# Reordering the opening of a cross-attention and eight-expert feed-forward kernel: probability sums in their own PSUM bank, output bias by TensorE, weight bounds in one turn, rows by GpSimd

**Trace summary.** The page is one execution under the profiler, slowest core; times in us unless marked ns, Lnnn a source line. Parts: engine busy times, 40 slices in busy tenths (PEclk is TensorE's granted clock), DMA queues, the critical chain, the costliest instruction groups (busy, mean ns, idle before and its releaser), DMA issues.

```text
span 338.0 us, 5459 instructions
## 1 busy us (share of the span) xinstructions
PE 321.6 (95%) x1838; PEld 167.0 (49%) x1838; DVE 225.8 (67%) x402; ACT 238.6 (71%) x439; POOL 194.3 (57%) x219
## 2 busy tenths in 40 slices
PE   7899779998999999999999999999999999999995
PEld 7677434444454345554544444454545444444464
DVE  6977898978877656666859678877664443343334
ACT  4878586699867766697855766787865765665664
POOL 6251387564754774776456764554565765556563
PEclk9979999999999999999999999999999999999999
DMA  3993100000001000000001000000000000000000
GB/s 107 351 354 110 40 8 2 0 0 2 2 11 30 19 2 8 23 3 0 2 13 44 4 3 31 0 3 0 2 1 3 0 0 31 2 0 0 4 0 31
DMA packets 14880, 10.51 MB, mean 31 GB/s; under 512 B 3842, under 2 KB 12804, under 8 KB 14852
## 3 DMA queue, kind: packets, MB, share of 16 engines
q1 hardware_dynamic: 14194, 10.13, 10.0%
q10 hardware_dynamic: 658, 0.04, 0.1%
HBM read 7.74 MB, written 1.05 MB: 26 GB/s over the span
## 4 chain that ended last, share of the span: by engine, by line
PE 70%; DVE 11%; ACT 8%; issue 6%; POOL 4%; POOLq 0%; DVEq 0%; ACTq 0%
PE ps L1175 19%; PE ps L1172 19%; PE ps L1169 19%; PE ps L1051 3%; PE ps L1042 2%; POOL hl L427 2%; ACT hh L613 2%; PE ps L1028 2%; DVE nmax L742 2%; DVE h L903 2%; DVE w L785 2%; PE ps L982 1%; DVE r_sum L758 1%; ACT w L550 1%; POOL rstd L365 1%
## 5 line engine op out<-in xcount | busy, mean ns | idle before, releaser
L427 POOL TENSOR_TENSOR hl<-h,hh 128x512 f16<-128x512 f32 (+1 forms) x131 | 149.3, 1143 | 112.3 <-ACT hh L613 112.1
L903 DVE SCALAR_TENSOR_TENSOR h<-ps,fac,sg 128x512 f32<-128x512 f32 (+1 forms) x81 | 58.4, 722 | 62.4 <-ACT sg L604 61.6
L1172 PE MATMUL ps<-xh,w 128*128 128x512 f16 (+1 forms) x264 | 98.4, 373 | 1.3 <-DVE w L785 1.2
L1169 PE MATMUL ps<-xh,w 128*128 128x512 f16 (+1 forms) x264 | 98.4, 373 | 0.9 <-ACT xh L547 0.5
L1175 PE MATMUL ps<-xl,w 128*128 128x512 f16 (+1 forms) x264 | 98.4, 373 | 0.0
L604 ACT ACTIVATE sg<-ps,fac 128x512 f32<-128x512 f32 (+1 forms) x81 | 53.8, 664 | 44.6 <-PE ps L1175 44.5
L613 ACT CAST hh<-h 128x512 f16<-128x512 f32 (+1 forms) x132 | 79.0, 598 | 4.3 <-DVE h L903 2.8
L1175 PE MATMUL ps<-hl,w 128*128 128x512 f16 (+1 forms) x132 | 49.2, 373 | 1.7 <-POOL hl L427 1.7
L906 DVE SCALAR_TENSOR_TENSOR gated<-sg,ps 128x512 f32<-128x512 f32 x51 | 34.9, 684 | 22.1 <-ACT sg L606 21.6
L1172 PE MATMUL ps<-hh,w 128*128 128x512 f16 (+1 forms) x132 | 49.1, 372 | 0.3 <-DVE w L785 0.3
L1169 PE MATMUL ps<-hh,w 128*128 128x512 f16 (+1 forms) x132 | 49.2, 373 | 0.1
(11 more groups left out here) (164 smaller groups left out, 321.1 us busy)
## 6 DMA issues: line engine op xcount, KB each, us to landing
w<-in_L_ffn_Wg SPq DMA_DIRECT2D x4, 512.0 KB, 7.9
w<-in_L_ffn_Wu SPq DMA_DIRECT2D x4, 512.0 KB, 8.5
w<-in_L_ffn_Wd SPq DMA_DIRECT2D x4, 512.0 KB, 9.2
x_sb<-in_x SPq DMA_DIRECT2D x3, 256.0 KB, 9.2
q_op<-q_hi SPq DMA_DIRECT2D x24, 32.0 KB, 1.9
out_rows<-y_sb SPq DMA_DIRECT2D x3, 256.0 KB, 2.1
q_op<-q_lo SPq DMA_DIRECT2D x12, 32.0 KB, 1.9
k_op<-k_rows SPq DMA_DIRECT2D x24, 8.0 KB
```

What stands on the lines that cost most here:

```text
L427: pool.tensor_tensor(hl[i % 4][:, cols], h32[:, i % 4, cols], hh[i % 4][:, cols], ALU.subtract).then_inc(s_hl, 1)
L903: nc.vector.scalar_tensor_tensor(out=h32[:, i % 4, cols], in0=ps[:, 2 + u % 2, cols], scalar=fac[:, 1:2], in1=sg[i % 2][:, cols], op0=ALU. ...
L1169: nc.tensor.matmul(dst, w16[:, m, e, cols], hi, start=start, stop=False)
L1172: nc.tensor.matmul(dst, w16[:, 3 + m, e, cols], hi, start=False, stop=False)
```

**Old kernel.**

- median of 3 runs: 339.11 us (338.88 to 339.21)
- the profiled execution's own time: 339.85 us
- its span: 338.0 us
- TensorE busy: 321.6 us (95%)
- VectorE busy: 225.8 us (67%)
- ScalarE busy: 238.6 us (71%)
- GpSimd busy: 194.3 us (57%)
- mean granted TensorE clock: 0.995 of full speed

**Task.**

```python
# x (8,256,128), ctx (8,64,64); 16 heads of 8; 8 experts, hidden 128, ffn 512
x = x + attn(layernorm(x), ctx, ctx)      # q = xn @ Wq + bq; k, v = ctx @ Wk + bk, ctx @ Wv + bv
                                          # softmax(q k^T / sqrt(8)) v, then @ Wo + bo
h = layernorm(x).reshape(-1, 128)
x = x + sum(silu(h @ Wg[e]) * (h @ Wu[e]) @ Wd[e] for e in range(8))
```

**Change tried.** For chunk 0, the sums of probabilities are products of their own into bank 0 and the values follow in another loop; the reciprocal waits for the sums alone. The Gram products and all weight bounds are in bank 6, the squares for the input bounds in bank 5. The output bias of chunk 0 is added by a one-row product on TensorE, no longer by GpSimd. The bound of the down weights is computed together with those of gate and up. The normalised rows of batch 1 and of chunk 1 come from GpSimd, where VectorE and ScalarE made them. Transposes and queries of chunk 1 move behind the first units of the feed-forward part. The query bias is requested in part after the context's copies. The transfers of the weights have another order, and the attention of chunk 1 starts one unit later. The diff, with context and the lists of semaphores cut:

```diff
...
-        SH0_BANK = ((6, 0, 6, 0), (1, 2, 1, 2))
-        KEY_BANK = SH_BANK
-        GRAM_BANK = 5
+        SH0_BANK = ((0, 7, 0, 7), (1, 2, 3, 1))
+        ONES0_BANK, SQ_BANK, GRAM_BANK = 0, 5, 6
+        KEY_BANK = (SC_BANK, SH_BANK, SH_BANK)
...
-        XT_BANK = (None, 1, SH_BANK, SH_BANK)
-        QC_BANK = (None, 1, SH_BANK, SH_BANK)
+        XT_BANK = (None, 4, SH_BANK, SH_BANK)
+        QC_BANK = (None, SH_BANK, SH_BANK, SH_BANK)
...
-        OFF = ((3, 8),) + ((1, 7),) * (NC - 1)
+        OFF = ((4, 9),) + ((1, 7),) * (NC - 1)
...
         def _(sp):
-            def weights(e):
-                for m in range(3):
+            def weights(e, order):
+                for m in order:
...
-            weights(0)
-            weights(2)
+            weights(0, (2, 0, 1))
+            weights(2, (2, 0, 1))
...
-                weights(e)
+                weights(e, (0, 1))
+            for e in range(4, E, 2):
+                weights(e, (2,))
...
-            pool.memset(k_rows16[96:P, :, :, :], A_TOP).then_inc(s_krow, 1)
+            pool.wait_ge(s_krow, 1)
+            pool.memset(v32[:, :, :, :], 0.0).then_inc(s_vz, 1)
+            pool.memset(nmax_parts[:, :, :, :], 0.0).then_inc(s_np, 1)
+            pool.memset(v_ones_all2[:, :], 0.0).then_inc(s_vone, 1)
+            for j in range(2):
+                for a in range(2):
+                    pool.wait_ge(s_vone, 2 * j + a + 1)
+                    pool.memset(v_ones_all2[LK * j:LK * j + LK, 32 * a + DH * j:32 * a + DH * j + DH], 1.0).then_inc(s_vone, 1)
...
             def add_bo(c):
-                if c == 0:
+                if c == 1:
...
-                pool.wait_ge(s_xn, 4 * c + 4)
+                pool.wait_ge(s_xn, 4 * c + T)
...
-            def second_shift():
-                pool.tensor_scalar(minus1[:, :], mv[:, 4:8, 0], -1.0, None, ALU.mult).then_inc(s_ms1, 1)
-                pool.wait_ge(s_ms1, 1)
-                pool.wait_ge(s_rstd, 3)
-                pool.tensor_tensor(shift1[:, :], minus1[:, :], rstd[:, 4:8], ALU.mult).then_inc(s_sh1, 1)
-            def clear():
-                pool.memset(v32[:, :, :, :], 0.0).then_inc(s_vz, 1)
+            def first_norm_rows(b):
+                pool.wait_ge(s_rstd, b + 1)
+                for t in range(T * b, T * b + T):
+                    pool.tensor_scalar(xn[:, t, :], x_sb[:, t, :], mv[:, t, 0:1], rstd[:, t:t + 1], ALU.subtract, ALU.mult).then_inc(s_xn, 1)
...
-            pool.wait_ge(s_krow, 2)
-            clear()
+            pool.wait_ge(s_vone, 5)
...
-            pool.memset(nmax_parts[:, :, :, :], 0.0).then_inc(s_np, 1)
-            pool.memset(v_ones_all2[:, :], 0.0).then_inc(s_vone, 1)
-            pool.wait_ge(s_vone, 1)
-            for j in range(2):
-                for a in range(2):
-                    pool.wait_ge(s_vone, 2 * j + a + 1)
-                    pool.memset(v_ones_all2[LK * j:LK * j + LK, 32 * a + DH * j:32 * a + DH * j + DH], 1.0).then_inc(s_vone, 1)
-            pool.wait_ge(s_vone, 5)
+            first_norm_rows(1)
...
-            add_bo(0)
+            pool.wait_ge(s_kop[1], 2)
+            pool.memset(k_rows16[96:P, :, :, :], A_TOP).then_inc(s_krow, 1)
+            pool.wait_ge(s_krow, 2)
...
+            root2(0)
...
-            second_shift()
-            root2(0)
+            for t in range(2):
+                norm_rows(1, t)
...
+            for t in range(2, 4):
+                norm_rows(1, t)
...
-            for b in range(CB, 2 * CB):
-                for h in range(2):
-                    key_operand(b, h)
+            for h in range(2):
+                key_operand(2, h)
...
-                    if c == 0 and k == 5:
+                    if c == 0 and k in (4, 6):
+                        key_operand(3, k // 2 - 2)
+                    if c == 0 and k == 15:
...
         def _(act):
-            for a in range(3):
-                act.dma_start(bq_op[32 * a:32 * a + 32, :], bq.rearrange("(r d) -> d r", r=R), allow_slow_non_contiguous=True).then_inc(s_bq, 16)
-            act.dma_start(bq_sb[:, :], bq.rearrange("(d a) -> d a", a=1)).then_inc(s_bq, 16)
...
+            def query_bias(a):
+                act.dma_start(bq_op[32 * a:32 * a + 32, :], bq.rearrange("(r d) -> d r", r=R), allow_slow_non_contiguous=True).then_inc(s_bq, 16)
+            for a in range(2):
+                query_bias(a)
...
+            query_bias(2)
+            act.dma_start(bq_sb[:, :], bq.rearrange("(d a) -> d a", a=1)).then_inc(s_bq, 16)
...
             def squares(n, src, rows, scratch):
-            act.wait_ge(s_sums0, 1)
-            act.wait_ge(s_ctx, 16)
-            squares(0, ctx_sb.rearrange("p n d -> p (n d)"), P, gated[1][:, 0:KT_TILES * DC])
-            squares(3, wq_sb[:, :], P, gated[1][:, KT_TILES * DC:KT_TILES * DC + D])
...
             def down_squares(n, scratch):
-            def second_rows(t):
-                if t == 0:
-                    act.wait_ge(s_sh1, 1)
-                    act.wait_ge(s_xnT_ps, 2)
-                nc.scalar.activation(xn[:, t, :], x_sb[:, 4 + t, :], ACT.Identity, scale=rstd[:, 4 + t:5 + t], bias=shift1[:, t:t + 1]).then_inc(s_xn, 1)
...
+            act.wait_ge(s_sums0, 1)
+            squares(3, wq_sb[:, :], P, gated[1][:, KT_TILES * DC:KT_TILES * DC + D])
...
-            nc.scalar.activation(sums[:, 4:5], bq_sb[:, :], ACT.Square).then_inc(s_sq, 1)
-            act.wait_ge(s_wk, 32)
-            squares(1, wk_sb[:, :], DC + 1, gated[0][0:DC + 1, 0:D])
...
-            down_squares(0, prob[:, 0:2, :])
+            act.wait_ge(s_ctx, 16)
+            squares(0, ctx_sb.rearrange("p n d -> p (n d)"), P, gated[1][:, 0:KT_TILES * DC])
+            act.wait_ge(s_wk, 32)
+            squares(1, wk_sb[:, :], DC + 1, gated[0][0:DC + 1, 0:D])
+            nc.scalar.activation(sums[:, 4:5], bq_sb[:, :], ACT.Square).then_inc(s_sq, 1)
...
+            down_squares(0, prob[:, 0:2, :])
...
-            down_squares(1, prob2[:, 0:2, :])
...
-            for t in range(4):
-                second_rows(t)
+            act.wait_ge(s_o_ps, 1)
+            down_squares(1, prob[:, 0:2, :])
+            down_squares(2, prob[:, 2:4, :])
...
-            act.wait_ge(s_o_ps, 1)
-            down_squares(2, prob[:, 0:2, :])
-            rows_T(1)
-            down_squares(3, prob[:, 2:4, :])
-            act.wait_ge(s_scaled, 3)
-            query_high(1)
...
+            down_squares(3, prob[:, 0:2, :])
...
             def y_out(c):
-                if c == 0:
-                    act.wait_ge(s_fac, 1)
...
+                    if i == 0:
+                        rows_T(1)
+                        weight_high(2, 0)
...
-                        act.wait_ge(s_ws, 2)
-                        weight_high(2, 0)
-                    if i == 2:
+                        act.wait_ge(s_scaled, 3)
+                        query_high(1)
+                    if i == 3:
...
-                    if i == 3:
+                    if i == 5:
...
+                        act.wait_ge(s_fac, 1)
...
             def first_norm_rows(b):
-                    nc.vector.tensor_scalar(xn[:, t, :], x_sb[:, t, :], mv[:, t, 0:1], rstd[:, t:t + 1], ALU.subtract, ALU.mult).then_inc(s_xn, 1)
+                    nc.vector.tensor_scalar(xn[:, t, :], x_sb[:, t, :], mv[:, t, 0:1], rstd[:, t:t + 1], ALU.subtract, ALU.mult).then_inc(s_xn0, 1)
...
             def key_parts(n):
-                    keys = ps[:, KEY_BANK, :].rearrange("p (b r k) -> p b r k", b=CB, r=R)
+                    keys = ps[:, KEY_BANK[n], :].rearrange("p (b r k) -> p b r k", b=CB, r=R)
...
-                    keys = ps[:, KEY_BANK, :].rearrange("p (b r k) -> p b r k", r=2, k=LK)
+                    keys = ps[:, KEY_BANK[n], :].rearrange("p (b r k) -> p b r k", r=2, k=LK)
...
+            def first_sums_inverse(b):
+                dve.wait_ge(s_os_ps, b + 1)
+                dve.wait_ge(s_wo_ps, b)
+                nc.vector.reciprocal(r_sum[:, :], ps[:, ONES0_BANK, 0:LQ]).then_inc(s_rs, 1)
+            def first_norm_out(b):
+                dve.wait_ge(s_o_ps, b + 1)
+                dve.wait_ge(s_rs, b + 1)
+                nc.vector.tensor_tensor(oT[:, :], ps[:, O_BANK[b], 0:LQ], r_sum[:, :], ALU.mult).then_inc(s_o, 1)
...
             def residual(b):
-                if b % CB == 0:
-                    dve.wait_ge(s_xbo, b // CB + 1)
+                if b >= CB and b % CB == 0:
+                    dve.wait_ge(s_xbo, b // CB)
...
             def bounds_squared():
-                nc.vector.tensor_scalar(bound2[:, :], ps[:, SH0_BANK[0][0], 0:4], 1e-24, 1e24, ALU.max, ALU.min).then_inc(s_bd, 1)
+                nc.vector.tensor_scalar(bound2[:, :], ps[:, SQ_BANK, 0:4], 1e-24, 1e24, ALU.max, ALU.min).then_inc(s_bd, 1)
...
-            first_norm_rows(1)
...
-            bounds_squared()
...
+            first_sums_inverse(0)
+            first_norm_out(0)
+            bounds_squared()
...
-            norm_stats(4, 8, s_x[2])
-            norm_out(0)
...
+            norm_stats(4, 8, s_x[2])
...
```

(186 more changed lines are left out.)

**Effect.** New time over old: 1.0416, so slower.

The changed kernel takes 352.84 us (median of 4 runs, 351.59 to 355.20) where the kernel before took 339.00: ratio 1.0416, 95% interval 1.035 to 1.0482. It is about 14 us slower. All runs of the changed kernel lie 12 us or more above those of before; they differ among themselves by 1%, and so does their mean granted clock (0.963 to 0.976).

A forecast was written before the change was run, and what follows sets the result against it. TensorE is busy nearly everywhere, but fed by VectorE up to about 66 us. Terms -0.6 + 0.6 + 1.2 - 0.8 - 0.4 + 0.3 = +0.3 us gave 339.4 us, range 337.3 to 341.5.

The forecast's parts named there:

- late query bias: Start of the kernel: query bias requested some 3 us later, arriving near 11 us, after the scores want it; 0.6 us lost.
- earlier context copies: Start of the kernel: gain from the earlier context copy, counted together with the hidden tile at 0.4 us.
- first expert product: Start of the feed-forward part, at 37.21 us before: put about 1.2 us later through the longer weight path.
- new work: Weight path: down bound joins the chain, four small products where one took 0.28 us; about 0.8 us more.
- The row path's gain: Batch 1's reciprocal: starts some 2 us sooner with sums alone first, but row statistics stand ahead; 0.6 us gain kept.
- TensorE takes in the queries in its idle time: Feed-forward part: chunk 1's transposes and 1.10 us of queries mostly fill TensorE's idle time; 0.3 us not hidden.
- VectorE's shorter work: VectorE, around 42 us: the separate down bound goes, about 0.8 us net saved.

**Why the prediction was wrong.**

The forecast was no real change, 339.4 us, within 337.3 to 341.5, with slower a little likelier than faster. The kernel took 352.84 us against 339.00. The main cause: TensorE came to a stop, or ran thin, in three places where it had not, and worked at half clock behind each, 26 us of the profiled run against 3.4 before. Of the 14.5 us by which the profiled span grew, 4.5 are TensorE idle and 10.0 are TensorE busy longer. The steps of the forecast, one by one:

**The late query bias was priced at 0.6 us; it costs 4.3 to 5.1.** The forecast had the danger, and put the request later than it was (3 us later; it was 2), but took the landing time of 4.1 us from the kernel before, where the transfer was requested at 3.6 us, ahead of the bulk of the weights. In the changed kernel it is requested at 5.6 us, while the transfers already move 322 GB/s (from 5.6 to 6.6 us; 64 in the kernel before from 3.5 to 4.5 us), and it took 7.4 us. ScalarE waited for it until 13.0 us, VectorE and TensorE behind it; TensorE stopped for 3.25 us. Behind the stop the scores and the next queries took 5.46 us, where they take 3.23 with the bias early: of the 5.2 us by which batch 1's projection came later for it, 2.9 were the wait and 2.2 the half clock. The 0.4 us that the forecast counted for the earlier context copies were gained (TensorE was ready for the scores at 10.9 us, where they started at 11.37 before) and were lost in this wait. With only the bias request late, the kernel before took 344.1 us instead of 339.0 to 339.8; with only the bias request early again, the changed kernel took 348.0 instead of 352.8. The Trainium skill, "DMA: Bandwidth & Descriptors", section "Queues, rings and completion order", says that each DMA engine alternates, packet by packet, between the queues that have work for it; the measured 4.0 to 4.1 us ahead of the weights and 7.4 to 8.2 us among them agree with that sharing, but no run separated it from other causes of the delay.

**The first expert product was put 1.2 us later; it came 8.8 us later.** 4.0 of these lay ahead of batch 1's projection: the 5.2 that the late bias cost there, less 1.15 gained on the row path. The other 4.8 lay between the projection and the first expert product, which grew from 5.6 to 10.4 us. The forecast had seen that the norms now come behind the row statistics and that the down bound joins the chain, but added up little more than the new work and did not lay the steps end to end. That new work was priced right, at 0.8 us: the four square products took 1.05 us where one took 0.28. The steps from the projection on are: projection with bias products, the last 16 Gram products, two steps of norms on VectorE, a transpose, two steps, a small product, the four square products, five scale steps, the second rows, a transpose, a copy. In the kernel before, the Gram products were done before the projection, and VectorE took the norms at 30.7 us, while TensorE was still on its way to it. With the bias early and the attention of chunk 1 one unit later (344.4 us), putting the Gram products and norms ahead of the projection again gave 342.1 us, and letting GpSimd add the output bias again gave 339.8 us. That is 4.5 us for the two, and the stretch fell from 10.5 to 7.5 us. It is not back at 5.6: the squares and the transposes behind them were at half clock in this last profile (1.75 and 1.95 us, where they take 1.05 and 1.09).

**The row path's gain of 0.6 us was right in kind.** With the bias early, batch 1's projection starts at 30.47 us against 31.62: 1.15 us gained by the separate sums and the other reordering, where 0.6 were forecast. The path was only in part the forecast one: the reciprocal starts 0.4 us sooner (28.17 against 28.59 us), and the rest comes of TensorE, which has no transposes and context products of its own between that batch's value products and the projection any more. In the changed kernel itself the late bias buries it.

**"TensorE takes in the queries in its idle time" failed.** The forecast put the transposes and queries of chunk 1, moved into the feed-forward part, at 0.3 us. The products themselves were no burden. But the query product was issued at 51.2 us and its result must be spread by 12 small copies, which the sync queue issues 0.64 us apart, before the scores of chunk 1 can start. The first copy was issued at 53.05 us and the last landed at 62.1; TensorE had reached the scores at 58.9 and stood still for 3.36 us. In the kernel before, the copies began at 34.6 us, ahead of the expert products, and no such wait was seen. With the bias early, starting that attention one unit later cut the wait from 3.41 to 2.24 us and the time by 3.6 us; in the two profiles 2.3 us of it lie behind the start of the expert products, where the edit acts. Behind the longer wait the clock was 0.57 for 4 us, behind the shorter it stayed at 1.00. Undoing the queries' move alone was not tried.

**VectorE's shorter work was right, but what it gave is not shown.** It was counted at 0.8 us. VectorE's busy time fell from 225.8 to 224.5 us, but at the stop for the copies VectorE was not what TensorE waited for: from 60 to 67.5 us it was busy 2.1 of 7.5 us. No run undid this part alone.

**The clock was not in the forecast at all.** TensorE's granted clock fell to 0.5, 1.2 GHz, behind thin stretches: from about 13 to 19 us behind the bias stop, in parts of 36 to 50 us, and from about 61 to 67 us behind the wait for the queries. With 2 us at the very end that makes 26 us at half clock against 3.4 before. The profile is of the slowest of four runs; the other three had 17 to 22 us. In these stretches an expert product of 512 columns starts every 0.43 us, at full clock every 0.22. The Trainium skill, "TensorE: Matmul & The Clock Gate", Part 1, "What's actually happening", says that the clock is set by how busy the engine has been recently; the rows agree: the clock was 0.50 from 13 to 16 us, after TensorE had been busy 0.89 of 3 us. With 15 transposes put into the bias stop, the time was 354.1 us, no better: the clock fell 3 us later instead. The rows of the first stage put the clock's share there at 2.2 us. For the whole kernel there is an estimate: TensorE is busy 10.0 us longer, its 16 added instructions are 2.6 us at full clock, so some 7.4 us are the clock's. No run removed the half clock and left the stops, so this share stays an estimate.

**The main cause, then, is not one wait.** In the order in which the parts were mended: the late query bias 4.9 us, the attention of chunk 1 arriving ahead of its queries 3.6, the Gram products and norms behind the projection 2.3, the output bias products on the path 2.2; together 13.0 of 13.8 us. The second of these was no step back, since the kernel before starts that attention earlier still: it shows that the wait for the queries costs time, and not what moving them cost. The 0.8 left stand as a ratio of 1.0021 (1.0001 to 1.0041) to the kernel before, barely clear of no difference. All the rest of the change was still in that last kernel. The single shares may depend on the order, since the clock ties them together; no other order was tried.

**What to carry to other kernels.**

A transfer's time to landing, read in one place of the trace, holds only for the traffic at that place: a small one moved behind the start of a bulk load must be priced by what it meets there. What waits for it should wait for its own data alone: here, by the trace, 1.8 us of ScalarE's wait were for a second transfer, behind the one that was needed (no run tried the narrower wait). When work is moved onto a chain, write the chain out step by step from the last common point to the first product that needs it; the sum of the added work is not the added time. And when a moved product feeds copies that are issued one by one, the whole train of copies moves with it.

**What the runs showed of the hardware that was not expected.**

The same four-byte-per-partition transfer took 4.0 and 4.1 us to land ahead of the weights (five kernels) and 7.4, 7.9 and 8.2 us among them (three kernels, one profile each).

Two kernels that do the same up to the first expert product (the bias early, the attention of chunk 1 as in the change and one unit later) reached it at 43.13 and 40.63 us in their profiles; at batch 1's projection they were still 0.4 us apart (30.47 and 30.09 us). The granted clock from 34 to 38 us was 0.50 in one and 0.86 in the other. Where a stretch is thin for TensorE, the clock can fall or not from program to program, and the time with it; the spread of 1% among the runs of the changed kernel, whose mean clock went from 0.963 to 0.976, fits this, but was not looked into.

A stop of TensorE did not always bring the half clock. Behind the stops of 3.36 and 3.41 us for the copied queries the clock fell (0.54 from 60 to 67.5 us, 0.57 from 58 to 62 us); behind stops of 2.24, 1.40 and 1.46 us at the same place in three other kernels it stayed at 1.00.
